# A perceiver layer's tail, run per token tile in four waves, with the selecting layer per pair

**Profiler page.** One profiled execution on the slowest core, in us unless ns is written; L12 is line 12 of the kernel. 1 busy time (PEld: TensorE's weight loads), 2 busy tenths in 40 slices (PEclk: granted clock), 3 DMA queues, 4 the chain that ended last, 5 costly groups with the idle time before them and its releaser, 6 DMA issues.

```text
span 448.4 us, 10254 instructions
## 1 busy us (share of the span) xinstructions
PE 378.8 (84%) x4178; PEld 271.2 (60%) x4178; DVE 340.1 (76%) x707; ACT 220.3 (49%) x434; POOL 201.5 (45%) x184
## 2 busy tenths in 40 slices
PE   1887879999999999999999999999969759552696
PEld 1343447766776767677676767767757535352575
DVE  3547948988997998899799889969978353637364
ACT  2342246567557656756765675576568200110031
POOL 2590206943881693488269248705736230100100
PEclk9998989999999999999999999999979667687599
DMA  8486955045406604631560462035000000000001
GB/s 313 146 207 144 361 156 118 21 148 116 108 10 200 152 12 148 149 75 36 177 150 9 150 156 66 3 88 135 2 2 1 1 0 0 0 1 1 1 1 48
DMA packets 15160, 40.49 MB, mean 90 GB/s; under 512 B 3780, under 2 KB 5444, under 8 KB 15108
## 3 DMA queue, kind: packets, MB, share of 16 engines
q1 hardware_dynamic: 14456, 38.78, 30.9%
q0 software_dynamic: 384, 0.79, 0.7%
q10 hardware_dynamic: 272, 0.26, 0.2%
HBM read 18.04 MB, written 0.52 MB: 41 GB/s over the span
## 4 chain that ended last, share of the span: by engine, by line
DVE 46%; PE 40%; issue 6%; ACT 5%; POOL 2%; DMA 1%; POOLq 0%
DVE unit_max L667 25%; PE pj L960 16%; DVE probs_lo L355 5%; DVE v_stack L661 5%; PE bank L899 3%; PE acc_banks L921 3%; PE max_banks L974 3%; DVE k_lo L656 2%; PE bank L1010 2%; PE pj L1010 2%; PE max_banks L1010 2%; DVE neg_max_hilo L674 2%; PE acc_banks L1010 2%; ACT probs L506 1%; PE bank L931 1%
## 5 line engine op out<-in xcount | busy, mean ns | idle before, releaser
L355 POOL TENSOR_TENSOR probs_lo<-probs 128x512 f16<-128x512 f32 x120 | 132.4, 1108 | 126.7 <-ACT probs L506 124.4
L506 ACT ACTIVATE probs<-bank 128x512 f32<-128x512 f32 (+1 forms) x208 | 123.3, 596 | 64.5 <-PE bank L899 63.6
L667 DVE TENSOR_REDUCE unit_max<-max_banks 128x1 f32<-128x401 f32 x256 | 133.7, 566 | 7.4 <-PE max_banks L974 6.9
L974 PE MATMUL max_banks<-k_stack,q_stack 96*128 96x401 f16 x256 | 86.7, 341 | 10.6 <-DVE unit_max L667 7.2
L355 DVE TENSOR_TENSOR probs_lo<-probs 128x512 f16<-128x512 f32 (+1 forms) x88 | 72.8, 837 | 16.3 <-ACT probs L506 16.3
L899 PE MATMUL bank<-q_stack,k_stack 98*128 98x128 f16 (+1 forms) x832 | 82.3, 222 | 1.6 <-ACT q_stack L548 1.1
L921 PE MATMUL acc_banks<-v_stack,probs 128*128 128x65 f16 (+1 forms) x832 | 73.3, 192 | 4.4 <-DVE probs_lo L355 2.9
L924 PE MATMUL acc_banks<-v_stack,probs_lo 128*128 128x33 f16 (+1 forms) x832 | 70.2, 179 | 0.0
L899 PEld LDWEIGHTS bank<-q_stack,k_stack 98*128 98x128 f16 (+1 forms) x832 | 60.1, 100 | 14.7 <-ACT q_stack L548 1.3
L921 PEld LDWEIGHTS acc_banks<-v_stack,probs 128*128 128x128 bf16 (+1 forms) x832 | 61.8, 98 | 9.7 <-DVE probs_lo L355 2.7
L960 PE MATMUL pj<-w_kv_hi,ctx 128*128 128x256 f16 (+1 forms) x208 | 57.7, 278 | 5.6 <-DVE k_lo L656 5.0
(11 more groups left out here) (204 smaller groups left out, 424.4 us busy)
## 6 DMA issues: line engine op xcount, KB each, us to landing
ctx<-ctxT SPq DMA_DIRECT2D x8, 1601.0 KB, 7.6
k_stack<-k_hi SPq DMA_DIRECT2D x128, 100.1 KB, 2.2
k_stack<-k_lo SPq DMA_DIRECT2D x64, 100.1 KB, 2.2
w_attn_sb<-w_attn SPq DMA_DIRECT2D x1, 1024.0 KB, 8.4
w_ffn_sb<-w_ffn SPq DMA_DIRECT2D x1, 1024.0 KB, 10.4
vectors<-vecs SPq DMA_DIRECT2D x1, 896.0 KB, 6.0
q_stack_all<-k_stack SPq DMA_DIRECT2D x12, 64.0 KB, 2.7
q_stack_all<-k_stack POOLq DMA_DIRECT2D x12, 64.0 KB, 2.6
```

The source lines that it names most:

```text
L355: eng.tensor_tensor(out=Plo[0:kn, g, :], in0=P32[0:kn, g, :], in1=P32[0:kn, g, :].bitcast(bf16)[:, 1::2], op=ALU.subtract).then_inc(done, 1)
L506: act.activation(P32[0:kn, g, :], bank[i % 2][0:kn, :], ACT.Exp, bias=EXP_SHIFT, scale=EXP_SCALE).then_inc(exp_done, 1)
L667: dve.tensor_reduce(m2[:, u // 4, u % 4:u % 4 + 1], ab2[:, u % 2, 0:UW], AX.X, ALU.max)\
L974: pe.matmul(ab2[:, u % 2, 0:UW], Qcur[nb][0:96, g, :, :].rearrange("p h q -> p (h q)"), Ks[nb][0:96, g, a:a + UW], start=True, stop=True). ...
```

**Old kernel.**

| what | value |
|---|---|
| time, median of 3 (range) | 450.47 us (447.89 to 450.96) |
| profiled execution: time / span | 450.21 us / 448.4 us |
| PE busy | 378.8 us (84%) |
| DVE busy | 340.1 us (76%) |
| ACT busy | 220.3 us (49%) |
| POOL busy | 201.5 us (45%) |
| chain that ended last | DVE 46%, PE 40%, issue 6%, ACT 5%, POOL 2%, DMA 1% |

**Reference program.**

```python
x = x + cross_attention(layernorm(x), ctx)            # 16 heads of 16, softmax over 1601 keys
y = layernorm(x); q, k, v = y@Wq.T+bq, y@Wk.T+bk, y@Wv.T+bv
s = layernorm(q) @ layernorm(k).T / 16
x = x + ((sigmoid(s - log(64)) @ v) @ Wo.T + bo) * layerscale
y = layernorm(x); gate = sigmoid(y @ Wg)
idx = top_k(gate, 32)                                 # per batch
o = attention(y[idx]) @ Wo                            # 16 heads among the 32 selected
x[idx] += o * gate[idx]
```

**Patch.** The tail becomes a list of (stage, tile) entries that every engine walks in the same order. Each stage works on one tile or one pair; banks are freed one by one. Each norm has columns of its own for its statistics. `wa`'s output part is multiplied by the layer scale once, ahead of the batches. In the selecting layer values are projected once per pair, the probabilities are transposed on VectorE in blocks of 32x32, and the product of probabilities and values runs for each head and batch on 32 rows. `BESIDE_LAST` is empty, so no stage runs beside the last batch.

```diff
+TILE_STAGES = ["OT", "X1", "XN", "XT", "QK", "V", "QN", "QT", "S2", "SG", "OO", "X2", "YN", "GA", "RK", "GZ"]
+PAIR_STAGES = ["K3", "Q3", "V3", "S3", "SX", "ST", "PV", "ZT"]
+BESIDE_LAST = []
+def tail_order():
+    early = [s[1:] for s in BESIDE_LAST]
+    left = {t: [(s, t) for s in TILE_STAGES if (s, t) not in early] for t in range(4)}
+    pair = [[(s, p) for s in PAIR_STAGES] + [("OU", 2 * p), ("OU", 2 * p + 1)] for p in range(2)]
+    order = []
+    while left[3]:
+        for t in range(3):
+            if left[t]:
+                order.append(left[t].pop(0))
+        if not left[1] and pair[0] and order[-1] != ("GZ", 1):
+            order.append(pair[0].pop(0))
+        order.append(left[3].pop(0))
+    while pair[1]:
+        order += pair[0][:1] + pair[1][:1]
+        del pair[0][:1], pair[1][:1]
+    return early, order
...
             run(before_last, 6, 7, 0)
-            run(last_phase, 7, None, 1)
+            run(last_phase(behind), 7, None, 1)
+            for stage in late:
+                step(("TAIL",) + stage, None, None, None, None)
...
+            pool.tensor_tensor(out=wa[:, :, 3 * D:4 * D], in0=wa[:, :, 3 * D:4 * D],
+                               in1=lscale.unsqueeze(1).to_broadcast([128, 2, D]), op=ALU.mult).then_inc(vec_ready, 1)
...
-            link(dve.reciprocal(sg, sg))
...
+                elif stage == "SG":
+                    if t == 0:
+                        dve.wait_ge(aT_zero, 1)
+                    dve.wait_ge(*done(f"s2{t}"))
+                    link(dve.tensor_scalar(sg[:, t, :], sg[:, t, :], 1.0, None, ALU.add))
+                    for b2 in range(2):
+                        rows = slice(64 * b2, 64 * b2 + 64)
+                        last = dve.reciprocal(aT[rows, t, rows], sg[rows, t, :])
+                    last.then_inc(aT_ready, 1)
...
+                elif stage == "ST":
+                    dve.wait_ge(p3_ready, n + 1)
+                    dve.transpose(pT[n].rearrange("p h n -> p (h n)"), s3[n].rearrange("p h n -> p (h n)"))\
+                        .then_inc(pT_ready, 1)
...
-                    for b in (2 * t, 2 * t + 1):
-                        last = product(o[:, D * (b % 2):D * (b % 2) + D],
-                                       [(xs4[:, c, b, :, :].rearrange("p r n -> p (r n)"), wf[:, c, 2 * D:3 * D])
-                                        for c in range(2)])
...
+                elif stage == "V3":
+                    finish(product(begin(f"v3{n}")[:, 0:D], [(xs[:, n, c, :], wf[:, c, 2 * D:3 * D])
+                                                             for c in range(2)]))
...
-                for g in range(4):
-                    for b in range(4):
-                        rows = slice(32 * b, 32 * b + 32)
-                        last = pe.matmul(o[rows, 68 * g:68 * g + 68], pT[t][:, g, rows], v3[:, 4 * t + b, g, :],
-                                         start=True, stop=True)
...
+                    for h in range(H):
+                        for b in range(4):
+                            rows = slice(32 * b, 32 * b + 32)
+                            last = pe.matmul(o[rows, 17 * h:17 * h + 17], pT[n][rows, h, :], v3[n][rows, h, :],
+                                             start=True, stop=True)
```

More of the change, by code:

```diff
@@ L219, in perceiver_layer @@
[L219 to L227, removed]
@@ L228, in perceiver_layer @@
-        pT = [words(P32, 512 * t, [4, 128]) for t in range(2)]
-        v3 = words(VsF[1], 0, [B, 4, 68])
+        qk = words(ctx32[0], 0, [NT, 2 * D])
+        v2 = words(ctx32[0], 2048, [NT, D])
+        qkT = words(ctx32[1], 0, [NT, 4, 128])
+        oT = words(ctx32[1], 2048, [NT, 2, 128])
+        sg = words(VsF[0], 0, [NT, NQ])
+        aT = words(VsF[0], 256, [NT, 128])
+        diag = words(VsF[0], 768, [NT, NQ])
+        cmp1 = words(VsF[0], 1024, [NT, NQ])
+        cmp2 = words(VsF[0], 1280, [NT, NQ])
@@ new lines, in perceiver_layer @@
+        sel = words(VsF[0], 1536, [NT, 2 * SEL])
+        xs = words(VsF[0], 1792, [2, 2, 128])
+        q3T = words(VsF[0], 2304, [2, 2, 128])
+        selT = words(VsF[0], 2816, [2, 128])
+        gsm = words(VsF[0], 3072, [8, NT])
+        kblk = [[Qall[:, :, :, :].rearrange("p g h n -> p (g h n)").bitcast(f32)
+                 [:, 2048 * p + 1024 * c:2048 * p + 1024 * c + 1024].rearrange("p (h n) -> p h n", h=8)
+                 for c in range(2)] for p in range(2)]
+        s3 = [words(KsF[1], 512 * p, [H, SEL]) for p in range(2)]
@@ L238, in perceiver_layer @@
[L238 to L261, removed]
@@ L264, in perceiver_layer @@
[L264 to L268, removed]
+        early, late = tail_order()
+        banks_of = {"K3": ["k3a", "k3b"], "GZ": ["gz", "selT"], "ZT": ["za", "zb"]}
+        single = {"OT": "ot", "X1": "x1", "XT": "xT", "QK": "qk", "V": "v", "QT": "qT", "S2": "s2", "OO": "oT",
+                  "X2": "x2", "GA": "gate", "Q3": "q3", "V3": "v3", "S3": "s3", "PV": "pv", "OU": "out"}
@@ new lines, in perceiver_layer, with done @@
+        uses = [f"{name}{n}" for stage, n in early + late
+                for name in banks_of.get(stage, [single[stage]] if stage in single else [])]
+        few = sum(len(banks_of.get(s, [1] if s in single else [])) for s, _ in early)
+        home = {u: 4 + i % 4 if i < few else i % 8 for i, u in enumerate(uses)}
+        norm_stages = [s for s in early + late if s[0] in ("X1", "QK", "X2")]
+        def done(name):
+            i = uses.index(name)
+            return bank_free[home[name]], sum(home[u] == home[name] for u in uses[:i + 1])
@@ L300, in perceiver_layer, with last_phase, walk @@
         bank_free = [sem(f"bank_free{i}") for i in range(8)]
[L301 to L314, removed]
+        ld_vec, ld_tw, vec_ready = sem("ld_vec"), sem("ld_tail_weights"), sem("vec_ready")
+        x1b_ready, ve_ready, rstd_ready, xln_ready = sem("x1b_ready"), sem("var_eps_ready"), sem("rstd_ready"), sem("xln_ready")
+        qkn_ready, aT_zero, aT_ready = sem("qkn_ready"), sem("aT_zero"), sem("aT_ready")
+        yln_ready, logit_ready, ge_ready = sem("yln_ready"), sem("logit_ready"), sem("ge_ready")
+        diag_ready, sel_ready = sem("diag_ready"), sem("sel_ready")
+        v3_ones, p3_ready, pT_ready = sem("v3_ones"), sem("p3_ready"), sem("pT_ready")
+        o3_ready, stored = sem("o3_ready"), sem("stored")
         dve_step = sem("dve_step")
         steady, first = schedule(), preparation()
-        before_last, last_phase = schedule(ahead=False), schedule(prepare=False, ahead=False)
-        def walk(engine, step):
+        before_last = schedule(ahead=False)
+        def last_phase(behind):
+            order = []
+            for s in schedule(prepare=False, ahead=False):
+                order += [("TAIL",) + e[1:] for e in BESIDE_LAST if s == ("S", e[0] + behind)] + [s]
+            return order
+        def walk(step, behind):
             def run(steps, b, n, j):
@@ L412, in _ @@
             for t in range(NT):
-                sp.wait_ge(res_ready, t + 1)
+                sp.wait_ge(*done(f"out{t}"))
                 sp.dma_start(out_rows[t], res[:, t, :]).then_inc(stored, 16)
@@ L449, in phase, with tail @@
                                            op=ALU.subtract).then_inc(clo_ready, 1)
+                    if b == B - 1:
+                        for e in BESIDE_LAST:
+                            if e[0] + 2 == i:
+                                tail(*e[1:])
                     if i not in rests_of(b):
                         probs_rest(pool, b, i, j, lo_pool)
+            def tail(stage, t):
+                if (stage, t) in norm_stages:
+                    k = norm_stages.index((stage, t))
+                    at = {"X1": slice(4 + t, 5 + t), "QK": slice(8 + 2 * t, 10 + 2 * t), "X2": slice(16 + t, 17 + t)}[stage]
+                    pool.wait_ge(ve_ready, k + 1)
+                    pool.tensor_tensor(out=rstd[:, at], in0=rstd[:, at], in1=minus_half[:, at], op=ALU.pow)\
+                        .then_inc(rstd_ready, 1)
+                if stage == "X1":
+                    pool.wait_ge(*done(f"x1{t}"))
+                    pool.tensor_tensor(out=x1b[:, t, :], in0=x1[:, t, :], in1=vec[:, 4, :], op=ALU.add)\
+                        .then_inc(x1b_ready, 1)
             pool.wait_ge(ld_vec, 16)
@@ L461, in _ @@
             phase(6, 0, False)
+            pool.wait_ge(vec_ready, 2)
+            pool.wait_ge(pv_done, HALVES * (B - 1) + 4)
+            pool.memset(aT[:, :, :], 0.0).then_inc(aT_zero, 1)
             phase(7, 1, False)
[L463 to L481, removed]
-            pool.wait_ge(gz_dve, 1)
-            for c in range(2):
-                pool.tensor_copy(xs4[:, c, :, :, :], xs[:, c, :].rearrange("p (b n) -> p b n", b=B).unsqueeze(2)
-                                 .to_broadcast([128, B, 4, SEL])).then_inc(four_ready, 1)
+            pool.wait_ge(st_ready, HALVES * B)
+            for p in range(2):
+                pool.memset(v3[p][:, :, 16:17], 1.0).then_inc(v3_ones, 1)
```

(213 more changed lines are left out.)

454 lines of the change are left out of this document (223 added, 231 removed).

**Estimate beforehand.** Hand-over was taken to bound the tail behind the last batch, TensorE and VectorE working in turn. Gains of 11 us from overlapping tiles and net 9 us in the selecting layer sum to 20 us: 430 us predicted, range 420 to 441.

**Effect.** Change in run time: -3.5%.

The changed kernel took 432.4 us (median of 4 runs, 432.11 to 434.68) against 449.18 us for the kernel before in the same comparison; the ratio is 0.9654 with a 95% interval of 0.9609 to 0.9699. Its profiled execution spans 430.5 us, 17.9 us less than the 448.4 us of before.

The account below looks back on a forecast made before the run.

Parts of the forecast that it names:

- 11 us from tiles overlapping in the two token-wise layers: Tail stretches 361 to 370 and 384 to 420 us: engines overlap on different tiles, 45 us becomes about 34.
- 9 us net in the selecting layer: Tail from 420 us on: gains from fewer value products, pair overlap and halved key masks, less smaller probability products; net 9 us.
- VectorE's growth, put at 5 us: Token-wise stages of the tail: narrow operations issued four times and the reciprocal cut into eight pieces add 5 us.
- The projections stay as they are: Projections between 370 and 384 us in the tail: claimed unchanged, no gain counted.
- 6 us for the values: Selecting layer: four value products become two of half the columns, 8 down to 2 us.
- 6 us for the pairs' overlap and halved key masks: Selecting layer: second pair's scores and softmax overlap the first pair's, wide key mask halves per pair; 6 us gained.
- 3 us for the small probability products: Selecting layer: 128 small probability products instead of 32 in the tail, about 3 us more.
- The strongest case for a slower time: Tail: waves stay serial on in-order queues, TensorE granted 0.50; about 455 us; slower by over 1% given 0.03.

**Why the prediction was right in its sum, and where its steps missed.**

The time, 432.4 us against 449.18 us before, lies in the range of 420 to 441 us, 2.4 us above the 430 us forecast. The forecast was two gains: 11 us from tiles overlapping in the two token-wise layers, and 9 us net in the selecting layer. Measured, they were 16.0 and 0.6 us when the tail is cut at the last selection mask, and 20.0 us and a loss of 3.4 us when it is cut at the first selection product. The sum held because the two misses were opposite, and that is luck.

**The main cause is that TensorE and VectorE work at the same time on different tiles.** With the hand-over of all four tiles at once put back, and every narrow instruction kept, the kernel took 457.47 us: 25 us more than the changed kernel, and 1.8% more than the kernel before. Up to the last selection mask at least 24.0 us of the changed kernel's 50.8 run on both engines at once, against 6.5 of 66.9 us before; with that hand-over put back it was 5.1 of 72.4 us. Some 2.8 of the 25 us are stricter waits on transposed tiles than the kernel before had. At most 6.2 us are TensorE's own time, which was granted 0.71 of its clock up to the first selection instead of 0.86. So the narrow instructions without the overlap would be a loss of some 5 to 8 us, and the overlap, with the clock that came with it, pays for that three to four times over. The prediction read the overlap rightly from busy times that add up to the stretch (18.6 and 27.1 us in 45). It left the clock out of this gain: up to the first selection the granted clock rose from 0.70 to 0.86, and TensorE's busy time fell from 38.78 to 33.73 us. VectorE's growth, put at 5 us, was half of that, 34.62 to 37.14 us up to the last selection mask, although the cut reciprocal alone cost 2.7 us more.

**"The projections stay as they are" missed, and the overlap was worth more than 11 us.** The query, key and value products of the second layer ran from 370.20 to 383.19 us before, the first of them at a granted 0.50, and take 10.5 us after (362.91 to 373.41 us) at 1.00. Ahead of them TensorE had waited 3.76 us for the first normalised tile before, and the clock was 0.50 from 365 us on; after, it waited 2.57 us and the clock stayed at 1.00. That is 2.5 of the 16.0 us; the other 13.5 are the stages around it, 6.1 us ahead of these products and 7.5 us behind them, forecast at 11 together. A further small part is no overlap of tiles: normalising the four tiles took 3.02 us before, beside GpSimd's additions on the same tiles, and 1.79 us after. The Trainium skill, in SBUF — State Buffer, section "Who interferes with whom", says that only the port pair shared by VectorE and GpSimd causes such contention. The trace agrees: the same four operations without GpSimd beside them took 1.38 us later in the kernel before.

**"Net 9 us" in the selecting layer failed; 0.6 us came.** Its terms were 6 us for the values, 6 us for the pairs' overlap and halved key masks, less 3 us for the small probability products.

- The values were sized rightly. Doing each value product four times over cost 6.4 us, of which 5.2 us stand in that kernel's chain of waits.
- The small probability products were sized roughly. On TensorE they took 1.16 us before and take 1.25 and 1.90 us after, 2.0 us more.
- The term that failed is the 6 us for the pairs' overlap and the key masks. There were hardly any waits to take away: in the kernel before, TensorE was busy for all 14 us from 420 to 434 us, as the forecast itself had read, and for 10.96 of the 12 us behind them:

```profile
434.00:446.00 12.00, 10.96 (x128) 8.93 (x120) 7.31 (x16) 3.11 (x6) 0.00 (x0) 1.00 0.07 23
```

The changed order makes waits there instead. Before, two of the four value products (434.22 to 437.94 us) ran behind the scores and filled TensorE's time while VectorE and ScalarE did the softmax. Now each stands ahead of its own pair's scores, and nothing follows the second pair's. So TensorE waits 2.20 us for the first pair's transposed probabilities and 0.88 us for the eviction of its product. Part of the 2.20 us is VectorE's order. The first pair's exponentials ended at 414.40 us, and VectorE took the second pair's maxima and subtraction before it transposed the first pair:

```profile
413.77 0.63 ACT L570 ACTIVATE k_stack<-k_stack 128x512 f32<-128x512 f32 x1
...
414.31 0.69 DVE L777 TENSOR_REDUCE max<-bank 128x16 f32<-128x512 f32 x1 [0.58 <-PE bank L986]
415.04 0.69 DVE L778 TENSOR_TENSOR k_stack<-bank,max 128x512 f32<-128x512 f32 x1
415.65 0.70 DVE L783 STREAM_TRANSPOSE k_stack<-k_stack 128x512 f32<-128x512 f32 x1
...
416.45 1.25 PE L998 MATMUL acc_banks<-k_stack 32*32 32x17 f32 x128 [2.20 <-issue]
...
417.76 0.26 DVE L788 RECIPROCAL o3r<-acc_banks 128x16 f32<-128x16 f32 x1 [1.41 <-PE acc_banks L998]
418.05 0.42 DVE L789 TENSOR_TENSOR k_stack<-acc_banks,o3r 128x256 f32<-128x256 f32 x1
418.39 0.70 DVE L783 STREAM_TRANSPOSE k_stack<-k_stack 128x512 f32<-128x512 f32 x1
```

The last lines show the same once more: the second pair's exponentials had ended at 416.39 us, 2 us before its transposition starts behind the first pair's eviction. That one cost TensorE nothing visible, since it came to the second pair's product only at 419.82 us. Another order was not tried. The key masks on ScalarE, 2.17 us a pair, are 4.3 us together where one of 3.03 us was, but TensorE was busy without a gap beside them.

- Left out of the net was TensorE's clock in this layer. In the changed kernel TensorE waits 5.82 us for the first gate, up to 395.4 us, and the clock is 0.50 from 396 to 408 us. It is 0.50 again from 419 to 425 us, behind the two waits on the first pair. The first of these is not new: in the kernel before TensorE waited 7.89 us there, and the first 6 us of the selecting layer ran at 0.50. The second is new, as the kernel before ran at 1.00 from 427 us to its end. On the whole the layer ran at 0.88 before and at 0.78 after. With products of constants in those waits the clock stayed at 1.00 and the time fell to 428.75 us, about 4 to 5 us, although those products add work. The Trainium skill, in TensorE: Matmul & The Clock Gate, section "What's actually happening", says that "the default state is throttled, and activity releases the throttle"; these runs agree, with 0.50 from 396 to 408 us without the products and 1.00 with them.

With 5 to 6 us gained by the values and 2 us lost to the small products, some 3 us were lost to the pairs' order and the clock together, where a gain of 6 was forecast. How they share it is open: the products of constants gave back 4 to 5 us, but the kernel before had lost a part of that too.

The strongest case for a slower time was waves that stay serial on a TensorE at half its clock, at 455 us. The kernel with the hand-over put back comes near it in time (457.47 us) but not in mechanism: its clock was 0.71 in these stages, and most of its loss is waiting. The case didn't come about because the hand-overs are per tile on every engine.

**What to carry to other kernels.**

Where two engines' busy times add up to the length of a stretch, try whether they work in turn. Here cutting the hand-over into pieces was worth three to four times what the narrow instructions cost, and the narrow instructions without it were a loss (457.47 us against 449.67 us for the kernel before). Before forecasting a gain from overlap in a stretch, look whether its busiest engine has any idle time there: TensorE was busy for 24.96 of the 26 us in which 6 us were forecast from the pairs. Ask too what a product that is to be cut was covering, and which clock stands behind each wait. When two chains share in-order queues, look for the place where one chain's step stands ahead of the other's ready work.

**What was not expected of the hardware.**

Products of constants that ended 1.89 us before the first gate did not keep the clock: 0.50 from 396 us as without them. Those that also filled the short waits between the gates and selections did: 1.00 from 396 to 408 us. With the first, TensorE was busy for 0.99 us of the 3 us from 393 to 396 us; with the second, for all 3.
